# Two-layer perceiver on 8 cores: scores of the scan and of the router on row groups of the array, self-attention's distances in halves

## The chip, the cores and the metric

The kernel runs on all eight cores of one Trainium2 chip. Cores 0 to 3 work on batch element 0, cores 4 to 7 on element 1. Each core computes nearly everything of its element and owns 32 of the 128 output rows, for which alone it does the last attention and the experts. Nothing is exchanged between cores. The metric is the device time of the slowest core in microseconds (us). All data are fp32. The engines are TensorE (PE), VectorE (DVE), ScalarE (ACT), GpSimd (POOL) and SyncE (SP), which issues the loads.

## The reference

`x` is (2, 128, 512), the context (2, 2048, 384). The reference adds six blocks to `x` one after the other:

```python
x = x + xattn0(layernorm(x), ctx)       # 8 heads of 64 over 2048 keys
x = x + gla_scan(layernorm(x))          # 16 heads, key width 16, value width 32
x = x + router_attention(layernorm(x))  # the 64 best of 128 rows, 16 heads of 32
x = x + xattn1(layernorm(x), ctx)       # one head over 2048 keys
x = x + self_attention(layernorm(x))    # 16 heads of 32
x = x + experts(layernorm(x))           # 16 experts of width 128
```

The three that matter here:

```python
# scan, per head
state = state * exp(g_t)[:, None] + k_t[:, None] * v_t[None, :];  o_t = q_t @ state
out = (silu(h @ Wg + bg) * headwise_layernorm(o)) @ Wo
# router: idx = top 64 of sigmoid(h @ Wg), attention among the chosen rows
attn = softmax(q @ k.T / sqrt(32)); out[idx] = (attn @ v @ Wo) * gate[idx]
# self-attention
scores = dot**2 / (|q|^2 + |k|^2 - 2*dot + 1e-6), later keys masked; softmax; @ v; @ w_out + b_out
```

## The kernel before, in words

It is written engine by engine. Each engine has one list of instructions that it runs strictly in order, and `wait_ge` on a semaphore is the only thing that ties the lists together. There is no scheduler: the order in the text is the order on the chip, and an instruction behind a wait waits too. `PS` is the whole PSUM, eight banks of 512 fp32 columns; a bank written by one stage must have been read before the next stage writes it. An fp32 matmul stands in the trace as two records of `LDWEIGHTS` and `MATMUL`.

**Scan** (PE L1500 to L1590). The scan is done as masked attention in four blocks of 32 time steps. Block `i` needs `k_dec[i]` (keys times their decay, time steps 0 to 32(i+1)) and decayed queries. PE computes, in this order: the projections to queries, gates of decay, keys and values (`split_mm` into bank 1), two of the four tiles of the output gate (`gate_tile(0)`, `gate_tile(1)`), the score blocks, `gate_tile(2)`, the weighing of the values (`gprob_t,gv`), the variance of each head (`gsq,head_sum`) with `gate_tile(3)` between its two halves, and the output product with `gwo`. Eight heads of width 16 share the 128 partitions of a query tile. So that one matmul of full height gives scores head by head, DVE writes `q_masked`: eight copies of the decayed queries `q_dec`, each with the rows of all other heads set to zero (L1036). DVE then multiplies the score blocks by the causal mask into `gprob_t` (L1054). ACT computes the gate's sigmoid as exp, ln(1+.), exp (`gsig`, L698 to L705), squares the weighed values (`gsq`), takes the inverse deviation (`grs`), and copies the rows `X` into the two banks of the output product (`lay_rows(2, ...)`), for which PE first opens the banks (`open_rows`).

**Router** (PE L1595 to L1690). The 64 chosen queries and keys stand below each other in `f_qk`; PE turns them, DVE copies the keys (`f_kt`, L1100) and writes the queries once per head with the other heads' rows zero (`f_qm`, L1101), and one matmul of full height per pair of heads gives the scores. DVE subtracts the maximum (`f_max`, `f_p`), ACT takes the exponential, PE turns the probabilities and weighs the values `f_v`.

**Self-attention** (PE L1789 to L1865). Per tile of four heads, `a_qm` holds -2q with the other heads' rows zero, `a_qm2` its square and `a_k2` the square of the keys. Bank 7 gets `a_kt,a_qm` (-2 dot), bank 2 is an accumulation of 1e-6 (`dist_eps,upto`), of the query norms (`quarter,a_qm`, all 128 columns) and of the key norms (`a_k,head_sum`). The keys `a_kt` are taken from one bank at once when all four tiles are there (L1214), `a_dot` in one copy (L1219); from `a_inv = bank 2 + a_dot` (L1223) on, the work goes in two halves of two tiles: ln and exp on ACT, product, mask and maximum on DVE, exp on ACT, the turn on PE. Behind the value product PE lays the own rows (`X,pick`) and turns the experts' selector (`e_sel_raw`) before it turns the probabilities.

`stay_warm` issues matmuls of the identity whose result nobody reads.

Of the kernel before, what the change touches and what calls it, by code (L numbers as in the profile page):

```python
# [18 lines left out]
ALU = mybir.AluOpType  # L19
ACT = mybir.ActivationFunctionType  # L20
AX = mybir.AxisListType
# [29 lines left out]
SCAN_BANKS = (0, 2, 6, 1)  # L51
WK_BANKS = (7, 5, 1, 3)
GATE_BANKS = (3, 3, 7, 6)
# [3 lines left out]
WEIGHED_BANKS = (4, 5)  # L57
# [15 lines left out]
def perceiver_program(nc, a, out):  # L73
    ctx = ExitStack()
    with ctx:
# [37 lines left out]
        head_scale = keep("head_scale", [P, HPT])  # L113
# [20 lines left out]
        hmean = keep("hmean", [P, GH])  # L134
        z = keep("z", [P, 1])
# [22 lines left out]
        a_nmax = keep("a_nmax", [P, KD])  # L158
        a_sum = keep("a_sum", [P, KD])
# [36 lines left out]
        q_masked = at("q_masked", PREG, [P, HPF, GF * P])  # L196
# [30 lines left out]
        f_qm = at("f_qm", VREG + 2048, [P, KD, 2, 2, CAP])  # L227
        f_kt = at("f_kt", VREG + 6144, [P, KD, CAP])
# [81 lines left out]

        def every_other(t, rows, i):
            return t[rows, :, :].rearrange("p (m i) t -> p m i t", i=2)[:, :, i, :]
# [59 lines left out]
        FXT0_DONE, FSELT_DONE, FQK0_DONE, FQK1_DONE, FV_DONE = range(1, 6)  # L372
        f_dve = sem("f_dve")
        FGATE_DONE, FXT1_DONE, FKT0_DONE, FQM0_DONE, FKT1_DONE, FQM1_DONE = range(1, 7)
# [13 lines left out]
        AXT_PS, AQP_PS, AQ_PS, AK_PS, ADOT_PS, ADEN_PS, AV_PS, APT0_PS, APT1_PS, AO_PS, AOP0_PS, AOP1_PS = range(1, 13)  # L388
        a_act = sem("a_act")
        AQM2_DONE, AK2_DONE, AD2_DONE, APT0_DONE = range(1, 5)  # L390
# [3 lines left out]
        AXT_DONE, AQP_DONE, AQM_DONE, AK_DONE, ADOT_DONE, AV_DONE, APT1_DONE, AOP_DONE = range(1, 9)  # L394
# [171 lines left out]
        def _(act):  # L566
# [128 lines left out]

            def gate_exp(m, event):
# [56 lines left out]
            for i, bank in enumerate((4, 0)):  # L753
                act.wait_ge(f_ps, (FQK0_PS, FQK1_PS)[i])
                copy(f_qk[:, HALVES[i]], PS[:, bank, 0:W]).then_inc(f_act, 1)
            for i in range(2):
                here = slice(4 * i, 4 * i + 4)
                act.wait_ge(fsub_done, i + 1)
                act.activation(f_p[:, here, :], f_p[:, here, :], ACT.Exp).then_inc(fexp_done, 1)
# [45 lines left out]

            inverse_root(4)
# [3 lines left out]
            act.wait_ge(a_dve, AK_DONE)  # L810
            act.activation(a_k2[:, :, :], a_kt[:, :, :], ACT.Square).then_inc(a_act, 1)
            act.wait_ge(a_dve, ADOT_DONE)
# [1135 lines left out]
```

## Time and profile before

| | us |
|---|---|
| the two runs shown | 257.09 and 291.97, median 274.53 |
| the profiled execution | 257.94 |
| its span on the slowest core (core 7) | 255.9 |
| spans of all cores | 253.9 to 255.9 |
| time outside the span | 2.0 |
| PE busy | 245.0 (96%) |
| DVE, ACT busy | 134.8, 117.0 |

The run of 291.97 was disturbed and is left out of comparisons. The busy share of PE says that it always has a matmul in flight, not that all of them are needed. What decides is the chain that ended last, stage by stage. All times below are from the start of the span of core 7.

### The profile page before, as it was taken

The page shows a single profiled execution, that of the slowest core. Times are in us where ns is not written, and L with a number is a line of the kernel's source. Part 1 is how long each engine was busy: PE and PEld are TensorE (multiplying, and loading weights), DVE is VectorE, ACT ScalarE, POOL GpSimd, SP SyncE. Part 2 cuts the span into 40 slices and gives each one's busy share as a digit, 9 for nine tenths or more (in the row PEclk, how much of TensorE's full clock was granted, in tenths as well). Part 3 has the DMA queues.
Part 4 walks back from the last instruction along what each step waited for, and adds up shares of the span by engine and source line. Part 5 has one row for each costly group of instructions (what it writes and reads, how often), then busy time and mean ns, then how long its engine had stood idle before and what let it go on. Part 6 is the DMA issues. An engine that isn't in the chain of part 4 may idle for free.

```text
span 255.9 us, 4359 instructions; the slowest of 8 cores (253.9 to 255.9 us)
## 1 busy us (share of the span) xinstructions
PE 245.0 (96%) x1743; PEld 197.8 (77%) x1743; DVE 134.8 (53%) x277; ACT 117.0 (46%) x270; POOL 32.6 (13%) x41
## 2 busy tenths in 40 slices
PE   7999999999999999999999999799999998999996
PEld 7878889888888788888787867666688897684652
DVE  0569264646066685767706694627312552537432
ACT  2177456355352777776734527732432332126210
POOL 1000700000000000000923100096322000100000
PEclk9999999999999999999999999999999999999999
DMA  5995800000000400588898852170069889999200
GB/s 141 279 299 45 231 4 4 1 0 0 3 0 10 154 3 0 133 255 274 219 283 263 279 164 111 19 270 0 3 41 257 316 246 265 293 252 328 104 4 13
DMA packets 24036, 35.58 MB, mean 139 GB/s; under 512 B 4208, under 2 KB 10432, under 8 KB 24016
## 3 DMA queue, kind: packets, MB, share of 16 engines
q1 hardware_dynamic: 23584, 34.52, 47.5%
q10 hardware_dynamic: 432, 0.79, 1.1%
q8 instruction: 14, 0.23, 0.4%
q14 instruction: 6, 0.05, 0.1%
HBM read 35.24 MB, written 0.07 MB: 138 GB/s over the span
## 4 chain that ended last, share of the span: by engine, by line
PE 84%; DVE 9%; ACT 4%; issue 2%; POOL 0%; DVEq 0%; ACTq 0%; POOLq 0%
PE PS L1276 70%; PE PS L1301 11%; PE PS L1886 3%; DVE bn L871 1%; DVE negmax L923 1%; DVE XN L879 1%; DVE negmax L926 1%; ACT rstd L590 0%; DVE mv L873 0%; ACT probs L627 0%; DVE xn_own L879 0%; ACT rstd L591 0%; ACT c_p L782 0%; DVE gate_junk L1080 0%; DVE c_max L1157 0%
## 5 line engine op out<-in xcount | busy, mean ns | idle before, releaser
L887 DVE TENSOR_TENSOR kst<-PS,kst 64x512 fp32r<-64x512 f32 x32 | 22.0, 689 | 23.4 <-ACT kst L576 22.8
L576 ACT ACTIVATE kst<-PS 64x512 fp32r<-64x512 f32 x32 | 19.0, 593 | 13.1 <-PE PS L1276 12.6
L627 ACT ACTIVATE probs<-PS,negmax 128x512 f32<-128x512 f32 x32 | 21.6, 687 | 5.8 <-DVE negmax L926 5.8
L923 DVE TENSOR_REDUCE negmax<-PS 128x1 f32<-128x1024 f32 x16 | 19.2, 1218 | 2.0 <-PE PS L1276 2.0
L1276 PE MATMUL PS<-ident 128*128 128x128 f32 x116 | 18.0, 310 | 1.6 <-POOL ident L509 1.6
L1276 PE MATMUL PS<-wkv_hi,ct_hi 128*128 128x512 f32 x48 | 19.1, 398 | 0.0
L1276 PEld LDWEIGHTS PS<-ident 128*128 128x128 f32 x116 | 16.8, 224 | 2.8 <-POOL ident L509 1.6
L1276 PE MATMUL PS<-wkv_lo,ct_hi 128*128 128x512 f32 x48 | 18.7, 390 | 0.0
L1276 PE MATMUL PS<-wkv_hi,ct_lo 128*128 128x512 f32 x48 | 18.7, 389 | 0.0
L1301 PE MATMUL PS<-ident,probs 128*128 128x128 f32 x128 | 18.2, 274 | 0.4 <-ACT probs L627 0.4
L1301 PEld LDWEIGHTS PS<-ident,probs 128*128 128x128 f32 x128 | 15.2, 140 | 4.2 <-ACT probs L627 1.3
L1276 PE MATMUL PS<-ct_hi,wkv_hi 128*128 128x512 f32 x48 | 18.0, 396 | 0.3 <-DVE wkv_lo L887 0.3
L1276 PE MATMUL PS<-ct_lo,wkv_hi 128*128 128x512 f32 x48 | 17.9, 394 | 0.0
L1276 PE MATMUL PS<-ct_hi,wkv_lo 128*128 128x512 f32 x48 | 17.7, 390 | 0.0
L554 POOL TENSOR_TENSOR cx_lo<-cx,cx_hi 128x1536 fp32r<-128x1536 f32 x4 | 13.7, 3442 | 31.4 <-DVE f_gate L1093 24.8
L933 DVE COPY probs_t<-PS 128x512 f32<-128x512 f32 x16 | 10.9, 686 | 9.2 <-PE PS L1301 9.2
L1276 PE MATMUL PS<-probs_t,vx 128*64 128x128 f32 x256 | 15.7, 276 | 0.0
L576 ACT ACTIVATE vx<-PS 128x512 f32<-128x512 f32 x14 | 8.4, 602 | 15.7 <-PE PS L1276 15.7
L1276 PEld LDWEIGHTS PS<-probs_t,vx 128*64 128x64 f32 x256 | 13.8, 137 | 1.4 <-issue 1.3
L1276 PE MATMUL PS<-kst,q_hi 128*128 128x512 f32 x32 | 14.3, 447 | 0.4 <-ACT probs L627 0.4
L540 POOL CAST gwv_hi<-gwv 128x512 fp32r<-128x512 f32 x4 | 2.5, 616 | 89.8 <-DMA gwo<-in_L_attn_Wo 89.8
L576 ACT ACTIVATE probs_t<-PS 128x512 f32<-128x512 f32 x16 | 9.5, 602 | 8.1 <-PE PS L1301 8.1
(324 smaller groups left out, 490.8 us busy)
## 6 DMA issues: line engine op xcount, KB each, us to landing
e_val<-in_L_ffn_values SPq DMA_DIRECT2D x4, 1024.0 KB, 12.8
cx<-in_ctx SPq DMA_DIRECT2D x2, 1536.0 KB, 10.7
ctx_in<-in_ctx SPq DMA_DIRECT2D x3, 768.0 KB, 9.4
wq_x<-in_L_xattn_Wq SPq DMA_DIRECT2D x1, 1024.0 KB, 15.4
wo_x<-in_L_xattn_Wo SPq DMA_DIRECT2D x1, 1024.0 KB, 5.6
gwv<-in_L_attn_Wv SPq DMA_DIRECT2D x1, 1024.0 KB, 7.1
gwg<-in_L_attn_Wg SPq DMA_DIRECT2D x1, 1024.0 KB, 12.6
gwo<-in_L_attn_Wo SPq DMA_DIRECT2D x1, 1024.0 KB, 15.2
```

The source lines that it names most:

```text
L554: pool.tensor_tensor(cx_lo[:, here, :], cx[:, here, :], cx_hi[:, here, :].bitcast(F32), ALU.subtract).then_inc(cxlo_done, 1)
L576: return act.activation(out_ap, in_ap, ACT.Copy, scale=scale)
L627: act.activation(probs[:, j, :], PS[:, j, :], ACT.Exp, bias=negmax[:, n:n + 1], accum_out=sums[:, n, j:j + 1]).then_inc(exp_done, 1)
L871: ins = dve.bn_stats(bn[0:rows, c, :], PS[0:rows, ROW_BANKS[i][c], 0:W])
L879: dve.tensor_scalar(xn[:, half], PS[0:rows, ROW_BANKS[i][c], 0:W], mv[0:rows, 0:1], rstd[0:rows, :], ALU.subtract, ALU.mult).then_inc(xn_r ...
L887: return dve.tensor_tensor(out_ap, full, high.bitcast(F32), ALU.subtract)
L923: ins = dve.tensor_reduce(negmax2[:, n, i:i + 1], PS[:, 2 * i:2 * i + 2, :], AX.XY, ALU.max, negate=True)
L926: dve.tensor_tensor(negmax[:, n:n + 1], negmax2[:, n, 0:1], negmax2[:, n, 1:2], ALU.min).then_inc(max_done, 1)
L933: dve.tensor_copy(probs_t[n % 3][:, j, :], PS[:, TURN_BANKS[(NCH * n + j) % len(TURN_BANKS)], :]).then_inc(pt_dve, 1)
L1276: return pe.matmul(bank_ap, lhsT, rhs, start=first, stop=last)
L1301: return pe.transpose(out_ap, in_ap, ident[0:n, 0:n])
L1886: ins = pe.matmul(PS[tile(g, OWN), bank, 0:width], lhsT(g, k), rhs(g, k), start=k == 0, stop=k == slices - 1)
```

## The change

**Scan.** The eight masked copies of the queries become two (`q_pair`): one with the even heads' rows, one with the odd heads'. ACT writes them, with a column of ones and zeros (`odd_even`) as scale. PE now reads 32 partitions at a time: row group `r` of the array holds two heads, and each group writes a bank of its own (0 to 3). Four blocks times two tiles times four groups are 32 matmuls of 32 rows and 64 moving columns where there were 8 of 128 rows and 256. The values move to bank 6. Only one tile of the gate stands ahead of the scores, three behind. DVE masks the scores once all four blocks are there, with an access pattern over four banks. The rows `X` are laid by DVE instead of ACT.

**Router.** ACT copies turned queries and keys as they are (`f_qkt`). Each head's scores are one matmul of 32 rows, 64 by 64; the two DVE steps are gone, the factor 1/sqrt(32) moves into the exponential. PE's order around them changes.

**Self-attention.** Keys, their squares, dot products and key norms go in halves, each with its own bank (3 and 6, 7 and 0, 2 and 4). The query norms are one column (`a_q2`, bank 1), with the 1e-6, and enter as the bias of the logarithm. `dist_eps,upto` is gone. The turn of the selector moves ahead of the stage, its copy on ACT ahead of the layernorm, the own rows between the turns of the probabilities, where two warming matmuls were.

```diff
-GATE_BANKS = (3, 3, 7, 6)
+GATE_BANKS = (5, 5, 7, 6)
...
 @block.scalar
+            act.wait_ge(own_ready, 6)
+            act.wait_ge(dq_done, 2)
+            for e in range(2):
+                act.activation(q_pair[:, e, :], q_dec[:, :], ACT.Identity, scale=odd_even[:, e:e + 1]).then_inc(qmask_done, 1)
...
             gate_sigmoid(0)
-            act.wait_ge(x_done, 2)
-            lay_rows(2, 1, 3)
             gate_exp(2, GU2_PS)
+            link(gate_exp(3, GU3_PS))
             square_weighed(0)
             square_weighed(1)
-            lay_rows(2, 0, 4)
             inverse_deviation(0)
-            link(gate_exp(3, GU3_PS))
             gate_sigmoid(1)
...
                 copy(f_qk[:, HALVES[i]], PS[:, bank, 0:W]).then_inc(f_act, 1)
+                act.wait_ge(f_ps, (FQKT0_PS, FQKT1_PS)[i])
+                copy(f_qkt[:, PAIRS_OF_TILES[i], :], by_tile((5, 2)[i], 2)).then_inc(f_act, 1)
...
+            for i, pair in enumerate(PAIRS_OF_TILES):
+                act.wait_ge(a_dve, (AK0_DONE, AK1_DONE)[i])
+                act.activation(a_k2[:, pair, :], a_kt[:, pair, :], ACT.Square).then_inc(a_act, 1)
+            act.wait_ge(a_dve, AQ2_DONE)
+            for i, pair in enumerate(PAIRS_OF_TILES):
+                act.wait_ge(a_dve, (ADOT0_DONE, ADOT1_DONE)[i])
+                act.activation(a_d2[:, pair, :], a_dot[:, pair, :], ACT.Square, scale=-0.5)
                 act.wait_ge(aden_done, i + 1)
-                link(act.activation(a_inv[:, pair, :], a_inv[:, pair, :], ACT.Ln))
+                for m in (2 * i, 2 * i + 1):
+                    ins = act.activation(a_inv[:, m, :], a_inv[:, m, :], ACT.Ln, bias=a_q2[:, m:m + 1])
+                link(ins)
...
 @block.vector
+            take_dot(0)
+            dve.wait_ge(a_ps, AQ2_PS)
+            dve.tensor_scalar(a_q2[:, :], PS[:, 1, 0:KD], SQ_EPS, None, ALU.add).then_inc(a_dve, 1)
+            distances(0)
+            take_dot(1)
+            distances(1)
...
 @block.tensor
                 for f in range(GF):
                     c = f * P + BLK * i
-                    ins = mm(PS[0:n, SCAN_BANKS[i], f * HPF * BLK:(f + 1) * HPF * BLK], k_dec[i][:, f, :],
-                             q_masked[:, :, c:c + BLK], True, True)
+                    for r in range(ROW_GROUPS):
+                        rows = tile(r, P // ROW_GROUPS)
+                        ins = mm(PS[0:n, r, i * P + 2 * BLK * f:i * P + 2 * BLK * (f + 1)],
+                                 k_dec[i][rows, f, :], q_pair[rows, :, c:c + BLK], True, True)
...
-                    for i in range(2):
-                        ins = mm(PS[:, bank, tile(2 * m + i, CAP)],
-                                 f_qm[:, 2 * half + m, i, :, :].rearrange("p h t -> p (h t)"), f_kt[:, 2 * half + m, :],
-                                 True, True)
+                    for head in range(HPT):
+                        i, h = divmod(head, 2)
+                        rows = tile(head, MDH)
+                        ins = mm(PS[tile(h, CAP), bank + i, tile(m, CAP)], f_qkt[rows, 2 * half + m, 0:CAP],
+                                 f_qkt[rows, 2 * half + m, CAP:2 * CAP], True, True)
...
+            pe.wait_ge(f_act, FSELT_DONE)
+            chosen_scores(0, 3)
+            turn_queries_and_keys(1, 2)
             chosen_values((0,))
-            turn_queries_and_keys(1, 2)
-            chosen_scores(0, 7)
-            chosen_values((1,))
-            pe.wait_ge(f_act, FSELT_DONE)
-            chosen_scores(1, 3)
-            chosen_values((2, 3)).then_inc(f_ps, 1)
-            turn_chosen_probs(0, 0)
+            pe.wait_ge(x_done, 4)
+            chosen_scores(1, 0)
+            chosen_values((1, 2))
+            turn_chosen_probs(0, 7)
+            chosen_values((3,)).then_inc(f_ps, 1)
             turn_chosen_probs(1, 2)
```

How the lists stand, in three places. PE in the scan, before; `x` counts equal rows, sizes are those of the output:

```order
L1276 MATMUL PS<-XT,gwg 128x128 x8
L1276 MATMUL PS<-q_masked,k_dec_155 32x256 x2
L1276 MATMUL PS<-q_masked,k_dec_156 64x256 x2
L1276 MATMUL PS<-q_masked,k_dec_157 96x256 x2
L1276 MATMUL PS<-q_masked,k_dec_158 128x256 x2
L1276 MATMUL PS<-ct_hi 128x256
L1276 MATMUL PS<-XT,gwg 128x128 x4
L1276 MATMUL PS<-ct_hi 128x256
L1276 MATMUL PS<-gprob_t,gv 32x128 x16
L1276 MATMUL PS<-gsq,head_sum 128x256
L1276 MATMUL PS<-XT,gwg 128x128 x4
L1276 MATMUL PS<-gsq,head_sum 128x256
```

PE in the scan, after the change:

```order
L1295 MATMUL PS<-XT,gwg 128x128 x4
L1295 MATMUL PS<-q_pair,k_dec_156 32x64 x8
L1295 MATMUL PS<-q_pair,k_dec_157 64x64 x8
L1295 MATMUL PS<-q_pair,k_dec_158 96x64 x8
L1295 MATMUL PS<-q_pair,k_dec_159 128x64 x8
L1295 MATMUL PS<-XT,gwg 128x128 x12
L1295 MATMUL PS<-ct_hi 128x256 x2
L1295 MATMUL PS<-gprob_t,gv 32x128 x16
L1295 MATMUL PS<-gsq,head_sum 128x256 x2
```

Two tiles of the gate (`gwg`, four matmuls each) have moved: one from ahead of the scores to behind them, one from between the variances to ahead of the weighing.

PE in the router, before:

```order
L1276 MATMUL PS<-fw_v,f_xt 64x256 x2
L1301 MATMUL PS<-ident,f_qk 128x128 x2
L1276 MATMUL PS<-f_kt,f_qm 128x64 x4
L1276 MATMUL PS<-fw_v,f_xt 64x256 x2
L1276 MATMUL PS<-f_kt,f_qm 128x64 x4
L1276 MATMUL PS<-fw_v,f_xt 64x256 x4
L1301 MATMUL PS<-ident,f_p 128x128 x4
```

PE in the router, after the change:

```order
L1295 MATMUL PS<-f_qkt 64x64 x8
L1320 MATMUL PS<-ident,f_qk 128x128 x2
L1295 MATMUL PS<-fw_v,f_xt 64x256 x2
L1295 MATMUL PS<-f_qkt 64x64 x8
L1295 MATMUL PS<-fw_v,f_xt 64x256 x4
L1320 MATMUL PS<-ident,f_p 128x128 x2
L1295 MATMUL PS<-fw_v,f_xt 64x256 x2
L1320 MATMUL PS<-ident,f_p 128x128 x2
```

The first scores stand ahead of the second turn of queries and keys, and the last slice of the values (`fw_v`) stands between the turns of the two halves of the probabilities.

PE in self-attention, before:

```order
L1276 MATMUL PS<-XT,aw_k 128x128 x8
L1276 MATMUL PS<-fold,a_qp 128x32 x4
L1276 MATMUL PS<-XT,aw_k 128x128 x8
L1276 MATMUL PS<-quarter,a_qm_207 128x128 x4
L1276 MATMUL PS<-a_kt,a_qm 128x128 x4
L1276 MATMUL PS<-a_k_205,head_sum 128x512
L1276 MATMUL PS<-aw_v,XT 128x512 x4
```

PE in self-attention, after the change:

```order
L1295 MATMUL PS<-XT,aw_k 128x128 x8
L1295 MATMUL PS<-fold,a_qp 128x32 x4
L1295 MATMUL PS<-XT,aw_k 128x128 x8
L1295 MATMUL PS<-a_kt,a_qm 128x128 x2
L1295 MATMUL PS<-quarter,a_qm_207 128x1 x4
L1295 MATMUL PS<-a_k_205,head_sum 128x256
L1295 MATMUL PS<-a_kt,a_qm 128x128 x2
L1295 MATMUL PS<-a_k_205,head_sum 128x256
L1295 MATMUL PS<-aw_v,XT 128x512 x4
```

The first half's dot products now stand ahead of the query norms, and each half has its own key norms.

## Rows read from the trace of the kernel before

**Rows 1.** The page, busy time by engine and the chain that ended last

```profile
PE 245.0 (96%) x1743; PEld 197.8 (77%) x1743; DVE 134.8 (53%) x277; ACT 117.0 (46%) x270; POOL 32.6 (13%) x41
...
PE 84%; DVE 9%; ACT 4%; issue 2%; POOL 0%; DVEq 0%; ACTq 0%; POOLq 0%
```

**Rows 2.** Timeline of the scan, up to the scores (start us, us, engine, line, what)

```profile
146.97 1.29 DVE L1036 TENSOR_TENSOR q_masked<-q_dec,head 128x512 f32<-128x512 f32 x2
147.21 1.94 PE L1276 MATMUL PS<-XT,gwg 128*128 128x128 f32 x16
...
149.08 4.11 PE L1276 MATMUL PS<-q_masked,k_dec 128*32 128x256 f32 x16
...
149.72 0.68 DVE L1041 TENSOR_TENSOR k_dec<-k_dec,k_sc 128x192 f32<-128x192 f32 x2
```

**Rows 3.** Timeline of the scan, from the masking to the output product

```profile
151.86 2.46 DVE L1054 TENSOR_TENSOR gprob_t<-PS,upto 32x512 f32<-32x512 f32 x4
...
154.69 1.08 PE L1276 MATMUL PS<-gprob_t,gv 128*32 128x128 f32 x32
155.40 0.82 ACT L709 ACTIVATE gsq<-PS 128x256 f32<-128x256 f32 x2 [0.54 <-PE PS L1276]
...
156.64 0.47 ACT L714 ACTIVATE grs<-PS,ln_eps 128x256 f32<-128x256 f32 x1
...
157.53 0.37 ACT L698 ACTIVATE gsig<-PS,g_nbg 128x128 f32<-128x128 f32 x1
...
157.93 0.42 ACT L704 ACTIVATE gsig<-gsig 128x256 f32<-128x256 f32 x1
...
160.41 1.99 PE L1276 MATMUL PS<-gwo,gyt 128*128 128x256 f32 x8 [0.21 <-DVE gyt L1070]
```

**Rows 4.** PE records of full height, of 64 rows, and the mean of one

```profile
172.58 1.00 PE L1276 MATMUL PS<-f_kt,f_qm 128*128 128x64 f32 x8
...
177.26 1.11 PE L1276 MATMUL PS<-f_v,f_pt 64*128 64x64 f32 x16 [0.20 <-DVE f_pt L1137]
...
L1276 PE MATMUL PS<-probs_t,vx 128*64 128x128 f32 x256 | 15.7, 276 | 0.0
```

**Rows 5.** Timeline of the router

```profile
171.87 0.38 ACT L576 ACTIVATE f_qk<-PS 128x256 f32<-128x256 f32 x1 [1.87 <-PE PS L1276]
172.30 0.20 PEld L1301 LDWEIGHTS PS<-ident,f_qk 128*128 128x128 f32 x2 [0.51 <-ACT f_qk L576]
...
172.99 0.68 DVE L1101 TENSOR_TENSOR f_qm<-PS,head_scale 128x512 f32<-128x512 f32 x1
...
175.13 1.08 PE L1276 MATMUL PS<-fw_v,f_xt 128*64 128x256 f32 x8
175.24 0.42 DVE L1111 TENSOR_REDUCE f_max<-PS 128x4 f32<-128x256 f32 x1 [0.73 <-PE PS L1276]
```

**Rows 6.** Timeline of self-attention

```profile
225.28 2.03 PE L1276 MATMUL PS<-XT,aw_k 128*128 128x128 f32 x16
...
227.29 1.16 PE L1276 MATMUL PS<-quarter,a_qm 128*128 128x128 f32 x8
227.35 0.69 DVE L1214 TENSOR_TENSOR a_kt<-PS,a_bqk 128x512 f32<-128x512 f32 x1 [0.78 <-PE PS L1276]
...
230.31 0.75 DVE L1223 TENSOR_TENSOR a_inv<-PS,a_dot 128x256 f32<-128x256 f32 x2 [0.24 <-PE PS L1276]
...
233.83 0.42 DVE L1230 TENSOR_REDUCE a_nmax<-a_p 128x2 f32<-128x256 f32 x1
```

**Rows 7.** Stretches with the granted clock (after the busy times), and PE's longest idle time

```profile
133.00:165.00 32.00, 30.09 (x228) 24.12 (x225) 20.96 (x49) 17.29 (x43) 3.44 (x2) 1.00 0.57 180
...
164.82 0.32 PE L1301 MATMUL PS<-ident,gsel 128*128 128x128 f32 x1 [0.86 <-ACT gsel L744]
```

**Rows 8.** DMA issues: KB, us from issue to landing; the second issue of `cx`

```profile
cx<-in_ctx SPq DMA_DIRECT2D x2, 1536.0 KB, 10.7
...
147.40 0.37 SPq L459 DMA_DIRECT2D cx<-in_ctx  x1
```

More of the change, by code:

```diff
@@ L134, in perceiver_program @@
         hmean = keep("hmean", [P, GH])
+        odd_even = keep("odd_even", [P, 2])
         z = keep("z", [P, 1])
@@ L158, in perceiver_program @@
         a_nmax = keep("a_nmax", [P, KD])
+        a_q2 = keep("a_q2", [P, KD])
         a_sum = keep("a_sum", [P, KD])
@@ L195, in perceiver_program @@
         gwo = at("gwo", GREG + 24576, [P, KD, D])
-        q_masked = at("q_masked", PREG, [P, HPF, GF * P])
+        q_pair = at("q_pair", PREG, [P, 2, GF * P])
         gprob_t = at("gprob_t", PREG + 8192, [P, GH, P])
@@ L803, in _ @@
                 copy(c_ot[:, d, :], PS[:, COT_BANKS[d], 0:P]).then_inc(cot_done, 1)
+            act.wait_ge(e_ps, ESELT_PS)
+            copy(e_selt[:, :, :], by_tile(2, KD, EXP_N)).then_inc(e_act, 1)
             inverse_root(4)
@@ L1029, in _ @@
             dve.wait_ge(g_ps, GQ_PS)
-            link(dve.tensor_tensor(q_dec[:, :], PS[:, 4, 0:GF * P], dq[:, :], ALU.mult))
+            dve.tensor_tensor(q_dec[:, :], PS[:, 4, 0:GF * P], dq[:, :], ALU.mult).then_inc(dq_done, 1)
             dve.wait_ge(g_act, KSC_DONE)
             for i in range(NBLK):
-                if i % 2 == 0:
-                    for f in range(GF):
-                        cols = slice(f * P + BLK * i, f * P + BLK * (i + 2))
-                        dve.tensor_tensor(q_masked[:, :, cols], q_dec[:, cols].unsqueeze(1).to_broadcast([P, HPF, 2 * BLK]),
-                                          head16[:, :].unsqueeze(2).to_broadcast([P, HPF, 2 * BLK]), ALU.mult
-                                          ).then_inc(qmask_done, 1)
                 n = BLK * (i + 1)
@@ L1072, in _ @@
             dve.wait_ge(gbias_in, 16)
-            for i in range(2):
-                gated(i)
-                scan_output(i)
+            gated(0)
+            dve.wait_ge(opened_ps, 4)
+            for c, half in enumerate(HALVES):
+                dve.tensor_copy(PS[:, ROW_BANKS[2][c], 0:W], X[:, half]).then_inc(laid_done, 1)
+            scan_output(0)
+            gated(1)
+            scan_output(1)
             moments(2)
@@ L1785, in _ @@
             add_context_output(2)
-            mm(PS[:, 2, :], upto[:, 0:1].to_broadcast([P, P]), dist_eps[:, :].to_broadcast([P, D]), True, False)
-            stay_warm(4, 7)
-            pe.wait_ge(own_ready, 6)
+            pe.wait_ge(esel_in, 16)
+            for k in range(KD):
+                ins = turn(PS[:, 2, tile(k, EXP_N)], e_sel_raw[:, tile(k)])
+            ins.then_inc(e_ps, 1)
+            stay_warm(6, 7)
+            pe.wait_ge(own_ready, 5)
             for k in range(KD):
@@ L1802, in _, with row_keys @@
             ins.then_inc(a_ps, 1)
-            def row_keys(m):
-                return full_mm(PS[:, 3, tile(m)], lambda k: aw_k[:, k, tile(m)], lambda k: XT[:, k, :], KD)
+            def row_keys(pair, bank):
+                for m in range(KD)[pair]:
+                    ins = full_mm(PS[:, bank, tile(m % 2)], lambda k: aw_k[:, k, tile(m)], lambda k: XT[:, k, :], KD)
+                ins.then_inc(a_ps, 1)
             pe.wait_ge(xt_ready, 7)
             pe.wait_ge(x_done, 7)
-            row_keys(0)
-            row_keys(1)
+            row_keys(PAIRS_OF_TILES[0], 3)
             pe.wait_ge(a_dve, AQP_DONE)
```

157 lines of the change are left out of this document (76 added, 81 removed).

## Prediction

> **What bounds the kernel now.** I read the page first: PE holds 84% of the chain that ended last, DVE 9%, ACT 4% [rows 1]. But PE's share there includes records that merely keep it busy, so I went on to the timeline of each of the three stages that the change touches and asked what each engine waits for. In the scan, the scores take PE 4.11 us, because each of their 16 records moves 256 columns through an array of which seven eighths hold masked zeros, and the last blocks wait for DVE, which is still writing `q_masked` and `k_dec` until 150.4 [rows 2]. Behind them comes a strict hand-over: masking on DVE, weighing on PE, squares on ACT, variance on PE, then five steps of ACT in a row, then the product at 160.41 [rows 3]. In the router the second half of the scores starts late, since DVE copies and masks 0.68 us and PE has values to do in between; `f_max` of that half waits 0.73 us for PE [rows 5]. In self-attention all four tiles of keys must be there before one is used: PE reaches the norms at 227.29, DVE's first distance is formed at 230.31, the last maximum at 233.83 [rows 6].
>
> **The pace of PE.** A record's length includes a tail that the next one overlaps; one of 128 columns has a mean of 0.28 us [rows 4]. Taking it off once and dividing by the gaps: gate tiles (1.94 - 0.28)/15 = 0.111 us a record [rows 2]; full height with 64 columns (1.00 - 0.28)/7 = 0.10; two groups of 64 rows with 64 columns (1.11 - 0.28)/15 = 0.055 [rows 4]; four groups of 32 columns, in the weighing, (1.08 - 0.28)/31 = 0.026 [rows 3]. So two row groups overlap by two, and four column groups by four. No row shows four row groups. I bound them by 0.026 (full overlap) and 0.10 (none), and take 0.026, because the row for two groups shows that each group loads and runs beside the other and the column groups show PE issuing at that rate.
>
> The Trainium skill (TensorE: Matmul & The Clock Gate, "Measured speedup vs the span model") gives 3.07 times for four row groups of 32. By it a record would cost an estimated 0.036 us, the scan's scores 0.6 us more than below, and the total 254.6.
>
> **Scan, up to the weighing.** `q_dec` is ready when `q_masked` starts, 146.97. ACT's two `q_pair` steps, each like a 128x256 step of 0.42 [rows 3], end at about 147.8. PE starts the single gate tile at 147.21 and is through after 8 x 0.111 at 148.1; a change of shape cost 0.09 before (147.21 + 16 x 0.111 = 148.99, scores at 149.08), so the scores start at 148.2, where they started at 149.08. What hides `q_pair` is this gate tile, on PE until 148.1; without it PE would stand still from 147.2 to 147.8, 0.6. DVE without 4 x 0.65 of masking has `k_dec` done by 148.1 (two of them take 0.68 [rows 2]). The scores are 64 records: 63 x 0.026 = 1.6, done at 149.85. Now two things run side by side. PE has three gate tiles, 24 x 0.111 = 2.7, plus 0.09: 152.6. DVE masks, now only when all four blocks are there, 149.85 + 0.28 + 2.46 [rows 3] = 152.6. Behind the masking wait nothing but PE's openings and the weighing; before, the weighing came 0.37 after it (151.86 + 2.46 = 154.32, then 154.69), now with a second opening about 0.5: 153.1 against 154.69, **-1.6 us**.
>
> **Scan, behind the weighing.** From the weighing to the second half of the product it is 160.41 - 154.69 = 5.72. In ACT's list the exponential of the last gate tile stands from 157.53 to 157.93, 0.40, between `grs` and the sigmoid [rows 3]; it is now done earlier, under the gate tiles. The copies of `X` leave ACT, but there they lay in its wait for the variance, so they give nothing, and on DVE they lie in its wait for `gsq`. That makes **-0.4**, the product at 158.4, **-2.0** for the stage. ACT reaches `cx_hi` at 157.5 instead of 159.5; the second `cx`, issued at 147.40 as before, lands around 158.1 [rows 8]. ACT would wait 0.6 there; two steps of 1.4 are then over at 161.0, and the next layernorm asks for ACT at about 161.1. Hidden, narrowly. Bounds for the stage: -1.2 (0.5 us more for scores, 0.3 for the cx transfer) to -2.4.
>
> **Router**, in the times of before. The first half's scores, 16 records, need only ACT's copy, and stand ahead of everything. The second turn starts at 172.30 as now, set by `f_qk` [rows 5]; it ends at 172.7, `f_qkt` is copied (0.38) by 173.15, the scores are over at 173.7, `f_max` may start at 174.0 instead of 175.24. But PE's list binds next: from 173.7 values of two slices (0.8 and a change of shape, 174.6), turn (0.3), last slice (0.43), its tail and ACT's copy of `f_v` (0.8): weighing at 176.2 against 177.26 [rows 4]. The maximum's own branch, 177.26 - 175.24 behind 174.0, gives 176.0. I take **-1.0**; -0.5 to -1.2.
>
> **Self-attention.** Keys are through at 225.28 + 16 x 0.111 = 227.06. Then in PE's list: 4 dot records to 227.5, 8 for the query norms to 228.4, 2 of 256 columns for the key norms to 228.85 (0.22 each), 4 to 229.3, 2 to 229.7. One column instead of 128 buys nothing: 64 columns cost 0.10, 128 cost 0.111. DVE: `a_q2` at 228.7, first distances 229.1 to 229.55. ACT's ln now comes in two steps of 128 columns, about 0.64 against 0.42, and can start at 229.6; before, it started after 230.31 + 0.42. Its exp ends at 230.7. The second half on ACT: square 0.35, ln 0.64, exp 0.42, over at 231.95. Then DVE's product, mask and maximum, 0.45 each: 233.3 against 233.83 + 0.42 = 234.25. **-0.9**; what is late next is as before, the exponential and the turn of the second half. The own rows and the missing warming lie in PE's waits for it, the selector's turn under the layernorm. Bounds: 0 (if ACT's extra steps run one behind another) to -1.1.
>
> **Sum.** 257.94 - 2.0 - 1.0 - 0.9 = **254.0 us**, 1.5% less. The profiled execution lies 0.85 above the undisturbed 257.09 of the runs shown; the median 274.53 contains a disturbed run and is no base.
>
> **Rivals.**
> 1. *Row groups do not overlap.* A record costs 0.111: scores 7.1 instead of 1.6, weighing at 158.6, less 0.4 behind it: scan +3.4. In the router a half takes 1.8: about +1.0. With -0.9: 261.4, slower than before. For it: no row has four row groups. Against it: two groups overlap [rows 4]. From -3.9 with 64 + 25 us per us of record price, it turns into a loss from 0.070 us a record on. 5%.
> 2. *They overlap in pairs.* 0.055: scan scores 3.5, scan -0.1, router -0.6, total 256.3. For it: this is the nearest row that has row groups at all. 12%.
> 3. *The shared bank.* In the router, heads 0 and 1 of a tile lie in different row groups and write different partitions of one bank. If such writes take turns, pairs remain: 16 x 0.055 = 0.9 instead of 0.4, router -0.5, total 254.5. Rows can't tell, since the two groups of rows 4 write two banks. The Trainium skill (TensorEngine Tiling (Array Packing), "Gotcha 1: PSUM Pressure") says that different row tiles cannot access one bank at the same time. 12%.
> 4. *The halves do not pay in self-attention*, because DVE and ACT are each other's next wait anyway: 254.9. 8%.
> 5. *More is hidden in it than I see*, over 5.2 us: 252 or less. 6%.
>
> The forecast has 57%. The rivals 2 to 4 and the 0.3% between executions span 252.3 to 256.9; outside lie rival 1, rival 5 and part of the rest, under 2 in 10. What can be told from no change is 2%, 5.2 us. Faster by more needs rival 5: 0.07. Slower by more needs 263.1, worse even than rival 1: 0.02. The rest, 0.91, lies within 2%.
>
> **What the changed profile would show.** Scores: 64 records in 1.9 us from 148.2, then gate tiles without a gap; if they take 3.5, rival 2. The weighing at 153.1, the second half of the product at 158.4. Router: 16 records in 0.7 us (1.2 for rival 3), the weighing 3.0 earlier than 177.26. Self-attention: last maximum 3.9 earlier than 233.83. I would also be wrong if the clock fell: it is granted at 1.00, the 2.4 GHz level, in this stretch, with PE idle for 0.86 at most [rows 7]. Between the two variances PE is now idle for about 1.2 us, since the gate tile that stood there is gone. No row shows PE at 1.2 GHz; there each us of its work on the chain would cost another.

## The result

| | us |
|---|---|
| kernel before, undisturbed runs | 257.09 to 257.64 |
| changed kernel, undisturbed runs | 253.12, 253.53 |
| median of all runs, before and changed | 257.27, 264.66 |
| ratio after / before | 0.9846, 95% interval 0.9828 to 0.9864 |

That is 4.0 us less (0.0154 of 257.2), against 3.9 forecast from the profiled execution. It lies within the 2% that the prediction calls no change. For a reason that stays open, two to six cores ran at a lower granted clock in 10 of the 12 runs of the changed kernel (263.7 to 265.1 us; in the profiled one 0.81 from about 160 us on) and some in 2 of the 10 before (291 to 292), and the ratio leaves these runs out.

The rows are those of core 2, whose clock was 1.00 throughout; its span is 250.0, in the kernel before it was 254.1. Lines from the changed part on have moved by 19 or so. `...` stands for rows left out. The page first:

```profile
PE 239.0 (96%) x1807; PEld 193.8 (78%) x1807; DVE 131.5 (53%) x274; ACT 119.2 (48%) x276; POOL 32.6 (13%) x41
...
PE 85%; DVE 8%; ACT 4%; issue 2%; POOL 0%; DVEq 0%; ACTq 0%; POOLq 0%
```

PE issues 64 more matmul records and is busy for less time (before, core 2 had 243.7 us; [rows 1] is core 7). The shares say nothing of where the 4 us came from; the stages do. The scan, rows of all engines in order of time, up to the weighing (answers to [rows 2]):

```profile
144.61 0.42 DVE L1046 TENSOR_TENSOR q_dec<-PS,dq 128x256 f32<-128x256 f32 x1
...
144.94 1.03 DVE L1051 TENSOR_TENSOR k_dec<-k_dec,k_sc 128x64 f32<-128x64 f32 x4
...
145.13 0.91 ACT L707 ACTIVATE q_pair<-q_dec,odd_even 128x256 f32<-128x256 f32 x2
145.33 1.05 PE L1295 MATMUL PS<-XT,gwg 128*128 128x128 f32 x8
...
146.31 1.76 PE L1295 MATMUL PS<-q_pair,k_dec 32*32 32x64 f32 x64
...
148.00 2.94 PE L1295 MATMUL PS<-XT,gwg 128*128 128x128 f32 x24
148.21 2.47 DVE L1064 TENSOR_TENSOR gprob_t<-PS,upto 32x512 f32<-32x512 f32 x4 [0.70 <-PE PS L1295]
...
150.73 0.50 PE L1295 MATMUL PS<-ct_hi 128*128 128x256 f32 x2
...
151.16 1.08 PE L1295 MATMUL PS<-gprob_t,gv 128*32 128x128 f32 x32
```

The scores take 1.76 us where they took 4.11. Then PE's gate tiles and DVE's masking run side by side and end within 0.3 us of each other (150.94 and 150.68): that is the cover that keeps three gate tiles off the path. Behind the weighing (answers to [rows 3]):

```profile
152.46 0.67 PE L1295 MATMUL PS<-gsq,head_sum 128*128 128x256 f32 x2 [0.22 <-ACT gsq L722]
...
153.68 0.42 ACT L728 ACTIVATE grs<-grs 128x256 f32<-128x256 f32 x1
154.00 0.40 ACT L717 ACTIVATE gsig<-gsig 128x256 f32<-128x256 f32 x1
...
154.24 0.67 PE L1295 MATMUL PS<-gsq,head_sum 128*128 128x256 f32 x2 [1.10 <-ACT grs L728]
...
155.78 2.84 ACT L584 ACTIVATE cx_hi<-cx 128x1536 fp32r<-128x1536 f32 x2
155.99 0.43 DVE L1082 TENSOR_TENSOR gyt<-guo,grs 128x256 f32<-128x256 f32 x1
```

On ACT nothing stands between `grs` and the two steps of the sigmoid any more; in [rows 3] an exponential did. PE is idle for 1.10 between the variances, and `cx_hi` waits for no transfer. The router (answers to [rows 5]):

```profile
168.36 0.44 PE L1320 MATMUL PS<-ident,f_qk 128*128 128x128 f32 x2
...
168.83 0.39 ACT L584 ACTIVATE f_qkt<-PS 128x256 f32<-128x256 f32 x1 [0.53 <-PE PS L1320]
...
169.36 0.46 PE L1295 MATMUL PS<-f_qkt 32*64 32x64 f32 x16
...
169.88 0.42 DVE L1119 TENSOR_REDUCE f_max<-PS 128x4 f32<-128x256 f32 x1 [0.67 <-PE PS L1295]
...
171.84 0.38 ACT L584 ACTIVATE f_v<-PS 128x256 f32<-128x256 f32 x1 [0.62 <-PE PS L1295]
...
172.27 1.11 PE L1295 MATMUL PS<-f_v,f_pt 64*128 64x64 f32 x16
```

Sixteen records of scores are done in 0.46 us, where eight took 1.00 in the kernel before [rows 4]. The weighing waits for ACT's copy of `f_v`. Self-attention (answers to [rows 6]):

```profile
222.12 0.61 PE L1295 MATMUL PS<-a_kt,a_qm 128*128 128x128 f32 x4
...
222.57 0.95 PE L1295 MATMUL PS<-quarter,a_qm 128*128 128x1 f32 x8
...
224.16 0.42 DVE L1235 TENSOR_TENSOR a_inv<-PS,a_dot 128x256 f32<-128x256 f32 x1 [0.45 <-PE PS L1295]
...
224.62 0.70 ACT L833 ACTIVATE a_inv<-a_inv,a_q 128x128 f32<-128x128 f32 x2 [0.45 <-DVE a_inv L1235]
...
225.35 0.42 ACT L835 ACTIVATE a_inv<-a_inv 128x256 f32<-128x256 f32 x1
...
225.67 0.40 ACT L830 ACTIVATE a_d<-a_dot 128x256 f32<-128x256 f32 x1
...
225.98 0.68 ACT L833 ACTIVATE a_inv<-a_inv,a_q 128x128 f32<-128x128 f32 x2
...
226.69 0.42 ACT L835 ACTIVATE a_inv<-a_inv 128x256 f32<-128x256 f32 x1
...
227.14 0.42 DVE L1246 TENSOR_TENSOR a_p<-a_d,a_inv 128x256 f32<-128x256 f32 x1
...
228.06 0.42 DVE L1249 TENSOR_REDUCE a_nmax<-a_p 128x2 f32<-128x256 f32 x1
```

From 224.62 to 227.11 ACT works without a gap (square, logarithm in two steps, exponential), and DVE's second product follows it at once. The eight records for the one-column query norms take as long as ones of 64 or 128 columns: (0.95 - 0.28)/7 = 0.10 each by the forecast's way of counting, and from the second on their starts are 0.111 to 0.112 apart, as those of the 64-column ones in [rows 4] are.

### The profile page after: what moved, and what is told of

It reads as the page before. It is cut to its first block, busy times and chain, and to the rows that moved or that the text cites. A ratio compares the mean times of both kernels' runs of the same rounds, so it can differ in the third digit from the quotient of the medians.

```text
span 262.6 us, 4490 instructions; the slowest of 8 cores (250.0 to 262.6 us)
## 1 busy us (share of the span) xinstructions
PE 253.6 (97%) x1807; PEld 204.6 (78%) x1807; DVE 131.3 (50%) x274; ACT 118.8 (45%) x276; POOL 32.4 (12%) x41
## 4 chain that ended last, share of the span: by engine, by line
PE 93%; DVE 3%; ACT 2%; issue 1%; POOL 0%; ACTq 0%; POOLq 0%; DVEq 0%
PE PS L1295 78%; PE PS L1320 11%; PE PS L1916 4%; DVE bn L886 1%; DVE negmax L938 0%; ACT probs L635 0%; DVE gate_junk L1096 0%; DVE ct_lo L902 0%; DVE wkv_lo L902 0%; ACT ct_hi L584 0%; DVE XN L894 0%; ACT grs L727 0%; DVE mv L888 0%; ACT grs L728 0%; DVE x_own L1290 0%
## 5 line engine op out<-in xcount | busy, mean ns | idle before, releaser
L1295 PE MATMUL PS<-ident 128*128 128x128 f32 x116 | 19.1, 326 | 1.6 <-POOL ident L517 1.6
L1295 PEld LDWEIGHTS PS<-ident 128*128 128x128 f32 x116 | 17.8, 238 | 2.6 <-POOL ident L517 1.6
```

The costliest lines, as they stand in the source:

```text
L1295: return pe.matmul(bank_ap, lhsT, rhs, start=first, stop=last)
```

## The experiments

All stages below are medians over the cores whose clock stayed at 1.00, read between starts of rows: the scan from `q_dec` to the second `gyt`, the router from `f_sel` to the weighing, self-attention from the last attention's output (`c_o`) to the end of the last `a_nmax`.

| kernel | scan | router | self-attention | ratio |
|---|---|---|---|---|
| before | 13.41 | 11.31 | 19.87 | 1 |
| scan alone | 11.36 | 11.31 | 19.87 | 0.9934 (0.9908 to 0.9960) |
| router alone | 13.42 | 10.27 | 19.87 | 0.9965 (0.9952 to 0.9978) |
| self-attention alone | 13.41 | 11.32 | 19.13 | 0.9968 (0.9945 to 0.9991) |
| changed | 11.36 | 10.27 | 19.13 | 0.9846 (0.9828 to 0.9864) |

**One part at a time.** Three kernels, each with one part of the change and the other two as before.

> The kernel before with the scan's part of the change alone. The prediction's working (weighing 1.6 us earlier, 0.4 less behind it) expects 2.0 us off the whole, ratio 0.992, all of it gained by the second half of the output product; router and self-attention keep their lengths. A rival, that part of the gain came from the three parts meeting (earlier transfers, earlier banks), expects under 1.6 us here.

> The kernel before with the router's part alone (f_qkt, row groups, PE's new order). The prediction expects 1.0 us off, ratio 0.996, gained between the choice (f_sel) and the weighing of f_v. The rival that the two heads in one bank take turns expects 0.5.

> The kernel before with self-attention's part alone. The prediction expects 0.9 us off, ratio 0.9965; read against the changed kernel, where the last maximum was 0.74 us earlier within its stage, I now expect 0.7 to 0.8, and the loss against 0.9 on ACT between the first ln and the second exp of a_inv. The rival, that the halves do not pay, expects 0.3 or less.

Each part gives in its stage what it gives in the whole: 2.05, 1.04 and 0.74 us. The parts don't disturb each other, and between and behind these stages the lengths agree within 0.05, but for 0.06 less between the last maximum and `a_pt` (2.59 before, 2.53 after). With these 0.06 the sum is 3.89, against 4.0 measured. The ratios say the same less sharply: their gains add up to 0.0133 (0.0066 + 0.0035 + 0.0032) against 0.0154 for the whole, with intervals of 0.001 to 0.003 each way. So the rivals of these three runs (a gain that comes only where the parts meet, heads that take turns, halves that do not pay) did not occur.

**The exponential of the last gate tile.** Put back behind the first inverse deviation, all else as changed:

```diff
             gate_exp(2, GU2_PS)
-            link(gate_exp(3, GU3_PS))
             square_weighed(0)
             square_weighed(1)
             inverse_deviation(0)
+            link(gate_exp(3, GU3_PS))
             gate_sigmoid(1)
```

> The changed kernel with the exponential of the last gate tile put back behind the first inverse deviation in ACT's list, where it stood before; nothing else. The prediction's term (0.4 us behind the weighing) expects the second half of the product 0.4 us later and the time 0.4 up. The rival, that the variance on PE or the products on DVE bind there, expects no difference over 0.1.

The scan's stage is 11.70, 0.34 more, where 0.4 was expected; the ratio, 0.9866 (0.9845 to 0.9886), cannot tell it from the changed kernel's. On ACT, core 0:

```profile
153.79 0.42 ACT L728 ACTIVATE grs<-grs 128x256 f32<-128x256 f32 x1
154.12 0.35 ACT L711 ACTIVATE gsig<-PS,g_nbg 128x128 f32<-128x128 f32 x1
154.50 0.42 ACT L717 ACTIVATE gsig<-gsig 128x256 f32<-128x256 f32 x1
```

The step in the middle takes 0.38 from its start to the next one's, and the stage is longer by nearly that. So of the 0.42 us that the way from the weighing to the second `gyt` lost (5.24 to 4.82), this one step is 0.34.

**The gate tile between the variances.** On top of the last kernel, PE's last gate tile goes back too:

```diff
             gate_tile(2).then_inc(g_ps, 1)
-            pe.wait_ge(gvc_done, 1)
-            gate_tile(3).then_inc(g_ps, 1)
...
             variance(0)
+            pe.wait_ge(gvc_done, 1)
+            gate_tile(3).then_inc(g_ps, 1)
             variance(1)
```

> As late_gate_exp, but the last gate tile stands between the two variances again, as in the kernel before. TensorE is then through with the gate tiles 0.8 us earlier, but VectorE is masking until about the same time as before, so the weighing comes at most 0.3 earlier (masking over at 150.68, gate tiles at 150.94, openings at 150.73 in the changed kernel). Expected: 0 to 0.3 us less than late_gate_exp, ratio 0.9855 to 0.9866, with TensorE busy where it was idle for 1.10. Rival: the second variance then waits for the gate tile's tail and the gain is gone or turns into 0.1 to 0.3 more.

It gives nothing of the 0 to 0.3 us expected: scan 11.77 against 11.70, ratio 0.9864 (0.9836 to 0.9892). PE is ready for the openings earlier and now waits for DVE's masking instead, and the weighing comes as late as before:

```profile
149.36 2.47 DVE L1064 TENSOR_TENSOR gprob_t<-PS,upto 32x512 f32<-32x512 f32 x4 [0.68 <-PE PS L1295]
...
151.88 0.50 PE L1295 MATMUL PS<-ct_hi 128*128 128x256 f32 x2 [0.68 <-DVE gprob_t L1064]
```

The three gate tiles behind the scores are free, as the forecast had it, and the idle time between the variances costs nothing. The 0.07 that the stage is longer lie behind the weighing: 5.24 instead of 5.16, as in the kernel before. There the exponential waits for the gate tile: it starts 0.39 behind `grs` instead of 0.33, when the tile has just ended. So the 0.42 are 0.34 of the exponential and 0.08 of the tile that it no longer meets.

**Order of the row groups.** Why do four groups run four times as fast? Two kernels keep all 64 records and change their order alone. In the first the two tiles of one row group are neighbours:

```diff
-                for f in range(GF):
-                    c = f * P + BLK * i
-                    for r in range(ROW_GROUPS):
-                        rows = tile(r, P // ROW_GROUPS)
+                for r in range(ROW_GROUPS):
+                    rows = tile(r, P // ROW_GROUPS)
+                    for f in range(GF):
+                        c = f * P + BLK * i
```

In the second row group 0 comes first in all four blocks, then group 1, and so on:

```diff
-            for i in range(NBLK):
-                n = BLK * (i + 1)
-                pe.wait_ge(kdec_done, i + 1)
-                for f in range(GF):
-                    c = f * P + BLK * i
-                    for r in range(ROW_GROUPS):
+            for r in range(ROW_GROUPS):
+                for i in range(NBLK):
+                    n = BLK * (i + 1)
+                    if r == 0:
+                        pe.wait_ge(kdec_done, i + 1)
+                    for f in range(GF):
+                        c = f * P + BLK * i
```

> The changed kernel unaltered, timed beside the others of this set and traced with all cores undisturbed. If the three part runs are additive it gives a ratio of 0.984 to 0.987 against the kernel before; from the end of the decayed queries to the second half of the output product 11.36 us, scores in 1.76.

> The changed kernel, but in each score block the two matmuls of one row group stand next to each other (group outside tile), where four different groups followed one another. Theory A, the overlap comes from neighbours in different groups: two records pairs in four then queue behind their own group; half of the overlap goes, the scores take about 3.5 us instead of 1.76, the scan up to 1.6 longer and the ratio near 0.990. Theory B, what paces the scores is the rate at which TensorE issues records, and a group has room for two matmuls at once: the scores stay at 1.8 us and the ratio at 0.985.

> The changed kernel, but the score matmuls of row group 0 of all four blocks come first, then all of group 1, and so on: 16 records of one group in a row. The wait for the keys of all four blocks thereby lies in the first group, which costs 0.2 us at most. Theory A, neighbours must lie in different groups: a record costs 0.10 as one of full height does, scores 63 x 0.10 = 6.3 us, the scan about 4 longer (the first 1.3 of it are hidden beside the gate tiles only if they stood ahead, which they don't), ratio near 1.000. Theory B, the issue rate paces them in any order: 1.8 us, ratio 0.985. In between would mean that the load and the multiplication of one group overlap by themselves: near 3.5 us.

For these three there is no ratio; the stages tell. The unaltered kernel repeats its stages (scan 11.35, scores 1.76). Pairs cost next to nothing, scores 1.86 and scan 11.48, on core 0:

```profile
146.85 1.86 PE L1295 MATMUL PS<-q_pair,k_dec 32*32 32x64 f32 x64
```

This refutes theory A in its first form: neighbours needn't differ. Sixteen records of one group in a row cost 7.95, which refutes theory B; theory A had expected 6.3. PE of the second kernel on core 1:

```profile
147.27 7.95 PE L1295 MATMUL PS<-q_pair,k_dec 32*32 32x64 f32 x64
155.15 4.67 PE L1295 MATMUL PS<-XT,gwg 128*128 128x128 f32 x24
```

And two stretches of its score records alone, where the columns are length, PE, PEld and ACT busy, granted clock, share of DMA, GB/s:

```profile
148.00:151.00 3.00, 3.00 (x31) 2.62 (x31) 0.00 (x0) 1.00 0.83 214
152.00:154.80 2.80, 2.80 (x18) 2.40 (x17) 0.00 (x0) 0.50 0.68 200
```

At clock 1.00 about 30 records take 3.0 us, 0.10 each (the count includes one that is cut by the edge): the price of a record of full height. So a row group by itself overlaps nothing, and what is saved comes from the number of groups in use at a time.

The starts of single records say it more exactly, and show what the mean hides: the price depends on the width of the stationary tile (`k_dec`, 32 columns in the first block, 128 in the last). From the second record of a block on, the records of this one group start 0.056, 0.058, 0.085 and 0.112 us apart for 32, 64, 96 and 128 stationary columns; 0.112 is also the distance of the full-height score records of the kernel before, which have 128. In the changed kernel four records, one of each group, start 0.007 apart, and the next four follow at the same 0.056, 0.058, 0.085 and 0.112: four cost what one costs here. The 0.10 and the 0.0235 are means over these four widths and over longer steps at each change of width (0.15 into the second and third block, 0.20 from the widest back to the narrowest).

But there is more in these rows: from 152 on the granted clock is 0.50, the 1.2 GHz level, although PE is busy without a gap, and the gate tiles behind it take 4.67 instead of 2.94. This happened on all eight cores; the scores took 7.78 to 9.67 us on them.

**Two groups at a time**, on top of the kernel with the late exponential:

```diff
-            for i in range(NBLK):
+            for groups in ((0, 1), (2, 3)):
+                for i in range(NBLK):
...
-                    for r in range(ROW_GROUPS):
+                        for r in groups:
```

> As late_gate_exp, but the score matmuls go through row groups 0 and 1 first, block by block and alternating, and then through groups 2 and 3. If the overlap is as large as the number of groups in use, a record costs half of what it costs in one group (about 0.09 at full clock, from the first 4 us of one_group_at_a_time) and twice the four groups' 0.024: 0.045 to 0.055, the scores 3.1 to 3.5 us, the masking starts that much later, ratio 0.992 to 0.994. If TensorE's issue were the limit of four groups, two would be nearly as fast: 2.0 us or less. The granted clock: in one_group_at_a_time it fell to 0.50 after 4.7 us in one group; here it stays at 1.00 if half of the rows in use is enough or 3.5 us is too short, and the kernel cannot tell these two apart.

The scores take 3.37 us, within the 3.1 to 3.5 expected, (3.37 - 0.28)/63 = 0.049 a record, the scan's stage 13.29 against 11.70. So a record costs 0.10, 0.049 and 0.0235 with one, two and four groups in use: each doubling halves it, and TensorE's issue is not the limit at four. The ratio, 0.9985 (0.9951 to 1.0019), is larger than the 0.992 to 0.994 expected and than 1.6 us of 257 explain, since on two of the eight cores of the profiled execution the clock fell here as well. Core 2, all instructions of two stretches (PE, PEld, DVE, ACT, POOL busy, then the clock):

```profile
147.00:150.00 3.00, 3.00 (x60) 2.49 (x61) 1.28 (x3) 0.00 (x0) 0.00 (x0) 1.00 0.89 220
151.00:153.00 2.00, 2.00 (x12) 2.00 (x11) 2.00 (x4) 0.44 (x2) 0.00 (x0) 0.50 0.85 230
```

Its scores and its gate tiles:

```profile
147.15 3.37 PE L1295 MATMUL PS<-q_pair,k_dec 32*32 32x64 f32 x64
150.45 4.53 PE L1295 MATMUL PS<-XT,gwg 128*128 128x128 f32 x24
```

These two cores took 254.3 and 254.4 us, the six others 252.4 to 253.3.

**Three other orders.** The traces point to three places where a step waits for one that could come earlier: the last slice of the router's values, the first half's key norms behind the query norms, and ACT's six steps in a row.

```diff
-            chosen_values((1, 2))
+            chosen_values((1, 2, 3)).then_inc(f_ps, 1)
             turn_chosen_probs(0, 7)
-            chosen_values((3,)).then_inc(f_ps, 1)
...
+            key_squares(0, 2)
             pe.wait_ge(a_act, AQM2_DONE)
...
-                act.activation(a_d2[:, pair, :], a_dot[:, pair, :], ACT.Square, scale=-0.5)
...
+                pool.tensor_tensor(a_d2[:, pair, :], a_dot[:, pair, :], a_dot[:, pair, :], ALU.mult).then_inc(ad2_done, 1)
```

> The changed kernel with three reorderings that its trace points to. Router: all slices of the values stand ahead of the turn of the first probabilities, since the copy of the values is what the weighing waits for (estimate 0.25 us less). Self-attention: the key norms of the first half stand ahead of the query norms on TensorE, and the first distances ahead of the query norm column on VectorE (0.17 less); and the squared dot products are formed by GpSimd instead of ScalarE, with the factor 1/4 folded into VectorE's product, because ScalarE has six steps in a row there (0.3 less). In sum 0.7 us less than the changed kernel, ratio about 0.982. Rival: GpSimd's square of 128x256 takes longer than the ln and exp of the same half, over 1.3 us, or slows VectorE beside it; then the maximum waits for it and the gain in self-attention is nothing or negative, ratio 0.985 or more.

There is no ratio here either. By the stages, router 10.31 (nothing of the 0.25 expected: the probabilities, turned later, arrive when `f_v` did), self-attention 18.84, 0.29 less where 0.47 was expected. The keys' part makes the first logarithm 0.34 earlier; behind it 0.06 is given back, because the second half now waits for DVE's distances and no longer for ACT. GpSimd is no hindrance, and whether its part gained anything was not tested by itself:

```profile
223.89 0.61 POOL L573 TENSOR_TENSOR a_d<-a_dot 128x256 f32<-128x256 f32 x1 [5.12 <-DVE a_dot L1231]
...
226.22 0.69 ACT L835 ACTIVATE a_inv<-a_inv,a_q 128x128 f32<-128x128 f32 x2 [0.18 <-DVE a_inv L1237]
```

Then the two orders that gained, with the late exponential:

> The changed kernel with the last gate exponential behind the first inverse deviation (0.34 us more, as the kernel late_gate_exp showed), the first half's key norms and distances ahead of the query norms, and the squared dot products on GpSimd. The trace of three_orders shows from the copy of the last attention's output to the last maximum 18.84 us against 19.13, and the router's part of three_orders, which gained nothing, is left out. So 0.29 less than late_gate_exp: ratio 0.9855 (late_gate_exp had 0.9866). Rival: the 0.29 disappears behind the last maximum, since the turn of the second probabilities waits for something else: ratio 0.9866.

Self-attention is 18.84 again and the scan 11.70, but the ratio is 0.9891, with an interval (0.9854 to 0.9927) that holds the 0.9866 of the late exponential alone: 0.29 us is less than this can tell. By these ratios none of the kernels so far is measurably better than the changed one.

**The logarithm in one step**, on top of the late exponential. This kernel's output is not the reference's: it leaves out the query norms of every second tile, for which it takes those of the tile before, and adds 64 instead of 1e-6. The edit:

```diff
-                for m in (2 * i, 2 * i + 1):
-                    ins = act.activation(a_inv[:, m, :], a_inv[:, m, :], ACT.Ln, bias=a_q2[:, m:m + 1])
-                link(ins)
+                link(act.activation(a_inv[:, pair, :], a_inv[:, pair, :], ACT.Ln, bias=a_q2[:, 2 * i:2 * i + 1]))
...
-            dve.tensor_scalar(a_q2[:, :], PS[:, 1, 0:KD], SQ_EPS, None, ALU.add).then_inc(a_dve, 1)
+            dve.tensor_scalar(a_q2[:, :], PS[:, 1, 0:KD], 64.0, None, ALU.add).then_inc(a_dve, 1)
```

> As late_gate_exp, but in self-attention the logarithm of each half is one step of 256 columns instead of two of 128. For that the bias is that of the half's first tile (and 64 instead of 1e-6), so the query norms of every second tile are left out. If self-attention gained less than forecast because the logarithm in two steps costs 0.28 us in each half (0.70 against 0.42), the way from the first logarithm to the last maximum falls from 3.85 us to about 3.4 and the whole by 0.3 to 0.5 against late_gate_exp (ratio about 0.985). Rival: VectorE is the bound in the second half, and the time falls by 0.1 or less.

Self-attention takes 18.85 instead of 19.13, 0.28 less, a little under the 0.3 to 0.5 expected; ratio 0.9837 (0.9810 to 0.9864). ACT's two logarithms, core 0:

```profile
225.06 0.51 ACT L832 ACTIVATE a_inv<-a_inv,a_q 128x256 f32<-128x256 f32 x1 [0.46 <-DVE a_inv L1233]
...
226.23 0.49 ACT L832 ACTIVATE a_inv<-a_inv,a_q 128x256 f32<-128x256 f32 x1
```

Each is 0.19 shorter than the pair that it replaces (0.70 and 0.68), 0.38 in both (the expectation had 0.28 each); the last maximum comes only 0.28 earlier. DVE is the next bound:

```profile
226.05 0.43 DVE L1244 TENSOR_TENSOR a_p<-a_d,a_inv 128x256 f32<-128x256 f32 x1
226.51 0.42 DVE L1245 TENSOR_TENSOR a_p<-a_p,later 128x256 f32<-128x256 f32 x1
226.97 0.42 DVE L1247 TENSOR_REDUCE a_nmax<-a_p 128x2 f32<-128x256 f32 x1
227.31 0.42 DVE L1244 TENSOR_TENSOR a_p<-a_d,a_inv 128x256 f32<-128x256 f32 x1
```

Its second product starts at 227.31, right behind the three steps of the first half, though ACT was through at 227.18.

## Why the prediction was right, and where a term was off

**The scan, up to the weighing: right.** From `q_dec` to the weighing it is 8.17 before (13.41 - 5.24) and 6.54 after (11.36 - 4.82), 1.63 less against 1.6. The record cost 0.0235 us, not 0.026, the scores 1.76 instead of 1.9. That four row groups overlap by four was right, and two_groups_at_a_time and one_group_at_a_time show it: a record costs what it costs in one group divided by the groups in use. That the size fitted so well is partly luck. The forecast gave every record one price, taken from the weighing, where 128 columns move against 32 stationary ones; here 64 move, the price goes from 0.014 to 0.028 (0.056/4 to 0.112/4) with the stationary width, and only the mean is near 0.026. The cover held as forecast: the gate tile hid `q_pair` (it ends at 146.04, the scores start at 146.31), and masking and gate tiles end within 0.3 us.

**Behind the weighing: right.** 0.42 less against 0.4; 0.34 of it is the moved exponential, by late_gate_exp, and 0.08 the gate tile, by gate_tile_between, which the forecast had at nothing. One detail missed: I had ACT wait 0.6 us for `cx`, hidden. It waits for nothing. The second issue of `cx` and its time to landing, core 2:

```profile
145.52 0.37 SPq L467 DMA_DIRECT2D cx<-in_ctx  x1
...
cx<-in_ctx SPq DMA_DIRECT2D x1, 1536.0 KB, 6.9
```

It lands at 152.4, long before 155.78; [rows 8] gave the median of two transfers, and I took it for the second one's.

**The router: right.** Relative to the turn of `f_qk`, the maximum starts 1.52 later (forecast 1.70) and the weighing 3.91 (forecast 3.90), bound by `f_v` as said. 1.04 less against 1.0. The scores themselves were mis-sized, 0.46 us where 0.7 was forecast, because their stationary tiles are 64 columns wide (0.058/4 = 0.015 a record); it changed nothing, as they were not what the weighing waited for.

**Self-attention: a term mis-sized**, -0.9 where it is -0.74. The first half follows the forecast: the distances start 2.04 behind the dot products' first record (forecast 229.1 - 227.06 = 2.04), its exponential ends 3.65 behind (3.64). Two sizes were off. ACT's second half (square, logarithm, exponential) takes 1.34 from 225.77 to 227.11, where I had 1.25, since I let the steps overlap by more than they do; one_ln shows that this chain sets the end. And the dot products start 0.17 before the keys' last record ends: by [rows 6] at 225.28 + 2.03 - 0.17 = 227.14, not at 227.06. With both the last maximum is over at 233.5, and the term is -0.75. A third size did no harm: 64 moving columns do not cost less than 128 (0.10 against 0.111 in the forecast), their starts are 0.112 apart too, with 128 stationary columns in both.

**The rivals.** 1, no overlap, and 2, pairs, are refuted by the scores' 1.76; one_group_at_a_time and two_groups_at_a_time show the times that they would have had, 0.10 and 0.049 a record. 3, the shared bank: 16 records in 0.46 us with heads 0 and 1 writing one bank is (0.46 - 0.28)/15 = 0.012 a record, where it needed 0.055. Heads 0 and 1 start 0.007 apart, and the next records of the same groups follow at 0.058, the distance that one group has by itself at this width, so nothing took turns. The Trainium skill (TensorEngine Tiling (Array Packing), "Gotcha 1: PSUM Pressure") says that different row tiles cannot access one bank at the same time; the trace does not agree for tiles that write different partitions of it. 4 is refuted by attention_only, 0.74. 5 did not occur.

The Trainium skill's 3.07 times for four row groups (TensorE: Matmul & The Clock Gate, "Measured speedup vs the span model"), measured with 512 moving columns, would have made the scores an estimated 2.5 us, by the 0.036 us a record of the forecast. With 64 moving columns the trace shows more: the first sixteen records of one_group_at_a_time take 1.43 us from the first to the last start, 0.095 each, and 0.095/0.0235 is 4.0 times. (The forecast's 254.6 by that figure also left out the router's part, 0.010 x 25 = 0.25.)

**The clock.** On the cores compared it stayed at 1.00 with PE idle for 1.10 between the variances. late_gate_exp has the same idle time at 1.00. What I had not thought of is that it can fall with PE busy: on all eight cores with one row group in use, on two with two groups. It is not a matter of the scan's row groups alone. On core 3 of attention_only, whose scan and router are the old ones, it fell to 0.50 at 178.6, in the router, and the output product `fw_o` took 3.59 us instead of 1.95. What makes it fall stays open. Had the scores been written group after group, this change would have been a loss: the spans of one_group_at_a_time are 258.3 to 260.6, those of the kernel before 253.9 to 255.9.

## What to carry to other kernels

When heads are narrow, read their operands by row group instead of masking whole tiles, and write the matmuls so that all four groups are in use within any few records. Up to 128 columns, price a record by the wider of its two operands, stationary and moving: in this case's rows that is what the distance of the starts follows. Count saved work only up to the next step that then comes last: here the scores were over 3.2 us earlier (3.45 instead of 6.67 behind `q_dec`), and 1.6 of that went into gate tiles and masking. Move short steps of the engine that is the chain into its idle time, and price several short steps in a row by their starts in the trace, not by their lengths less a guess.

## What the runs showed of the hardware

- Records of 64 moving columns cost 0.10 us with one row group of 32 in use, 0.049 with two, 0.0235 with four, as means over the scan's four widths; two neighbours in one group cost 0.1 us in all over 64 records (1.86 against 1.76).
- Records of one row group start 0.056, 0.058, 0.085 and 0.112 us apart with 32, 64, 96 and 128 stationary columns (64 moving columns); with four groups, each four records keep the same distances.
- With 128 stationary columns, records of 1, 64 and 128 moving columns all start 0.111 to 0.112 us apart. In the weighing, with 32 stationary and 128 moving columns and four column groups, each four records follow the last four at 0.109. So in these rows the wider of the two sets the pace.
- TensorE's granted clock fell from 1.00 to 0.50, the 1.2 GHz level, while PE was busy without a gap: on all eight cores during the scores with one row group, on two of eight with two, on none with four. It rose again during the full-height gate tiles. On one core it also fell during the router of attention_only.
- Row groups that write different partitions of one bank ran side by side: 16 records in 0.46 us.
